# Value products of an attention kernel taken for two key blocks at a time

### Which function is being tuned?

```python
qkv = x @ qkv_w.T + qkv_b                       # (8, 1024, 3 * 768), x after the group norm
bias = rel_h_attn[..., :, None] + rel_w_attn[..., None, :]
scores = jnp.einsum('bnqd,bnkd->bnqk', q, k) * scale + bias
attn = jax.nn.softmax(scores, axis=-1)
out = jnp.einsum('bnqk,bnkd->bnqd', attn, v)
return out @ proj_w.T + proj_b                  # and x is added to it
```

### What was edited?

`values` is called for two key blocks, one behind the other. This happens in steps 2, 4 and 6 and in the first step of the next pair, instead of for one block in every step; the wait for `raw_out`, which guards `ps_o`, moves with the first of them from step 1 to step 2. The number of products and their order among themselves are as before.

```diff
--- before.py
+++ after.py
@@ -898,6 +898,11 @@
                                               start=(kb == 0), stop=(kb == KB - 1))
                 mm.then_inc(pv_done, 1)
 
+            def value_blocks(n, s, kb):
+
+                values(n, s, kb - 1)
+                values(n, s, kb)
+
             def denominators(n):
 
                 if before(n, NIT - 3):
@@ -942,7 +947,7 @@
                 if more:
                     offsets(n + 2, (0,))
                 if positive(n):
-                    values(n - 1, 1 - s, KB - 1)
+                    value_blocks(n - 1, 1 - s, KB - 1)
                 scores(n, s, 0, 0, 2)
                 if more:
                     offsets(n + 2, (1, 2))
@@ -964,9 +969,10 @@
                         offsets(n + 2, (3,))
                     scores(n, s, i // 3, kb, i % 3)
                 tile(6)
-                if kb == 1 and positive(n):
+                if kb == 2 and positive(n):
                     pe.wait_ge(raw_out, n)
-                values(n, s, kb - 1)
+                if kb % 2 == 0:
+                    value_blocks(n, s, kb - 1)
                 if kb == 1 and positive(n):
                     denominators(n - 1)
                 tile(7)
@@ -978,7 +984,7 @@
                 for kb in range(1, KB):
                     step(n, s, kb)
             pairs(pe, pair)
-            values(NIT - 1, 1, KB - 1)
+            value_blocks(NIT - 1, 1, KB - 1)
             denominators(NIT - 1)
```

### What does the profiler show before the change?

The page is one execution under the profiler, slowest core; times in us unless marked ns, Lnnn a source line. Parts: engine busy times, 40 slices in busy tenths (PEclk is TensorE's granted clock), DMA queues, the critical chain, the costliest instruction groups (busy, mean ns, idle before and its releaser), DMA issues. The chain is left out here.

```text
span 4231.5 us, 54056 instructions
## 1 busy us (share of the span) xinstructions
PE 4076.2 (96%) x17552; PEld 2765.7 (65%) x17552; DVE 2391.7 (57%) x2840; ACT 1760.6 (42%) x1908; POOL 1143.8 (27%) x446
## 2 busy tenths in 40 slices
PE   6999999999979999999999999999999999997999
PEld 6888898888855555555555555555555555556887
DVE  4222212222127777777777777777777777763332
ACT  3212121121135555555555555555555555541111
POOL 1000000000013444444444444444444444440000
PEclk9999999999989999999999999999999999998999
DMA  5333323333254444444444444444444444424554
GB/s 197 134 114 127 142 99 141 136 131 114 98 152 100 117 124 119 120 119 120 119 120 119 120 119 120 119 120 119 120 120 120 119 120 119 122 64 175 207 188 154
DMA packets 446018, 540.51 MB, mean 128 GB/s; under 512 B 237870, under 2 KB 288046, under 8 KB 444812
## 3 DMA queue, kind: packets, MB, share of 16 engines
q1 hardware_dynamic: 445964, 539.79, 44.5%
HBM read 312.02 MB, written 227.26 MB: 127 GB/s over the span
## 5 line engine op out<-in xcount | busy, mean ns | idle before, releaser
L744 DVE TENSOR_REDUCE half_max<-aux 128x1 f32<-128x512 f32 x1504 | 1008.0, 684 | 516.6 <-PE aux L862 515.1
L694 ACT ACTIVATE prob<-ps_s 128x1024 f32<-128x1024 f32 x768 | 782.1, 1025 | 882.3 <-PE ps_s L886 880.1
L632 POOL TENSOR_TENSOR prob_sum<-prob_sum,prob 128x1024 f32<-128x1024 f32 x288 | 684.7, 2378 | 633.6 <-ACT prob L694 626.3
L897 PE MATMUL ps_o<-prob,v 128*64 128x512 f32 x3072 | 743.6, 605 | 0.0
L862 PE MATMUL aux<-k_hi,q_hi 128*128 128x512 f32 x1504 | 598.4, 423 | 10.8 <-DVE half_max L744 10.3
L765 DVE TENSOR_TENSOR prob_sum<-prob_sum,prob 128x1024 f32<-128x1024 f32 x288 | 521.7, 1811 | 22.8 <-ACT prob L694 14.4
L886 PE MATMUL ps_s<-q_hi,k_hi 128*128 128x512 f32 x1536 | 501.6, 408 | 19.2 <-ACT prob L694 19.2
L886 PE MATMUL ps_s<-q_max,k_lo 128*128 128x512 f32 x1536 | 483.7, 396 | 0.0
L886 PE MATMUL ps_s<-q_lo,k_hi 128*128 128x512 f32 x1536 | 479.0, 393 | 0.0
L862 PEld LDWEIGHTS aux<-k_hi,q_hi 128*128 128x128 f32 x1504 | 263.3, 187 | 326.3 <-issue 190.7
L346 PE MATMUL ps_qkv<-x_hi,w_hi 128*128 128x512 f32 x1152 | 450.0, 391 | 9.2 <-issue 9.2
(11 more groups left out here) (84 smaller groups left out, 4926.8 us busy)
## 6 DMA issues: line engine op xcount, KB each, us to landing
rel_d<-offs SPq DMA_DIRECT2D x96, 512.0 KB, 2.9
q_hi_d<-out_slots SPq DMA_DIRECT2D x96, 256.0 KB, 2.1
q_lo_d<-out_slots SPq DMA_DIRECT2D x96, 256.0 KB, 2.4
k_hi_d<-out_slots SPq DMA_DIRECT2D x96, 256.0 KB, 2.1
k_lo_d<-out_slots SPq DMA_DIRECT2D x96, 256.0 KB, 2.3
v_d<-out_slots SPq DMA_DIRECT2D x128, 192.0 KB, 2.1
qp<-q_hi_d SPq DMA_DIRECT2D x48, 512.0 KB, 6.3
qp<-q_lo_d SPq DMA_DIRECT2D x48, 512.0 KB, 7.9
```

The source lines that it names most:

```text
L632: nc.gpsimd.tensor_tensor(prob_sum[:, 0, :], prob_sum[:, 0, :], prob[:, 0, kb % SLOTS, :], ALU.add).then_inc(sums[0], 1)
L694: nc.scalar.activation(prob[:, e, kb % SLOTS, :], ps_s[:, e, :], ACT.Exp).then_inc(exp_done, 1)
L744: nc.vector.reduce_max(half_max[:, t:t + 1], aux[:, (t % 2) * HALF:(t % 2 + 1) * HALF], AX_X).then_inc(max_done, 1)
L897: mm = nc.tensor.matmul(ps_o[own[e], cols], v[s][:, kb, own[e]], prob[:, e, kb % SLOTS, cols], start=(kb == 0), stop=(kb == KB - 1))
```

### How long did it take before?

| | before |
|---|---|
| median of three runs | 4232.72 us |
| span of the profiled execution | 4231.5 us |
| TensorE busy (PE) | 4076.2 us, 96% |
| VectorE busy (DVE) | 2391.7 us, 57% |
| ScalarE busy (ACT) | 1760.6 us, 42% |
| GpSimd busy (POOL) | 1143.8 us, 27% |
| PE busy from 2403.31 to 2456.22 us (one pair) | 51.60 of 52.91 us |
| DVE busy in the same stretch | 40.35 us |
| granted TensorE clock from 1410 to 3560 us | 1.00 |
| row maximum of a tile on DVE (L744) | 684 ns mean, x1504 |
| wait of the denominators (L912) for ACT's copy (L651), 1400 to 3600 us | 32.7 us, x42 |
| wait of the scores (L886) for the exponentials (L694), same stretch | 14.6 us, x42 |
| wait of the tiles (L862) for the row maxima (L744), same stretch | 7.1 us, x40 |

### Did it help?

Change in run time: +6.6%.

The changed kernel takes 4513.42 us (median of four runs, 4510.44 to 4516.76) against 4232.74 us: ratio 1.0662, 95% interval 1.0647 to 1.0677, or 281 us more. The profiled execution spans 4511.6 us.

What follows compares the result with a forecast made beforehand. TensorE's fixed order was taken to bound the attention stage (a pair 52.9 us, 51.6 busy). Terms summed to 5.3 us a pair, over some 46 pairs 245 us, giving 4475 us, between 4405 and 4525, slower by 5.7%.

Steps and rivals of the forecast that it cites:

- Steps 3 and 5 stay as long without their group, less 0.1 us, and steps 2, 4 and 6 grow by 1.6, 1.5 and 1.4 us: Attention stage, between tiles: VectorE's add and reduction set the stretches, so groups removed save nothing; doubled ones cost 1.4 to 1.6 us each.
- the sum: Forecast loss per pair of heads on TensorE's path: 1.7 + 1.6 + 1.5 + 1.4 - 0.1 - 0.75 = 5.3 us.
- the 3.90 us: Time from the place-6 tile to the next step's place-2 tile before the change (2423.88 to 2427.78), said to be set by VectorE.
- The first step grows by 1.7 us and step 1 loses nothing: A pair's start: the denominators already wait 0.77 us for ScalarE's copy and would wait some 2.6; the first step gains 1.7 us.
- Step 7 gives back 0.75 us: End of a pair: the transpose, at 2445.50 before, need only follow VectorE's last reduction, ending at 2444.65; 0.75 us less.
- Four merges save about 1 us a pair: Gain on TensorE from values' groups run straight behind one another: about 1 us a pair, most of a 1.4 us bound.
- The prediction's own price for a second group: Estimated TensorE time of a values' group straight behind another: 1.7 us, where one alone holds it 1.87 us.
- The outcome on the other side: VectorE and ScalarE run ahead, covers not needed, 1 us or more by pair remains: about 4180 us; chance of faster 0.04.

### Why was the prediction right in direction and close in size, and where it missed?

**The main cause of the 281 us is lost cover.** TensorE runs its instructions in a fixed order, and the eight value products of a key block, 1.87 us long, stood where the next instruction would otherwise wait for another engine. Moving such a group away saves little or nothing there, and it costs 1.71 us where it is put. With only the two merges in the middle made (blocks 2 and 3 in step 4, blocks 4 and 5 in step 6) the kernel took 4356.9 us, 123 us more than before, and TensorE's wait for VectorE's row maxima rose from 10.3 to 119.5 us. With VectorE's adds cut to 16 of 1024 columns in the fully changed kernel that wait fell to 20.5 us. The two stretches that had lost their group then took 2.55 and 2.72 us instead of 3.61 and 3.77; in the kernel before, with its groups there, they took 3.69 us with the short adds and 3.69 and 3.77 us with the whole ones.

- *Steps 3 and 5 stay as long without their group, less 0.1 us, and steps 2, 4 and 6 grow by 1.6, 1.5 and 1.4 us.* The stretches around the ends of steps 3 and 5 went from 3.69 to 3.61 us and stayed at 3.77 us; those around the ends of steps 2, 4 and 6 grew by 1.59, 1.55 and 1.36 us. With the middle merges alone a pair grew from 52.78 to 55.43 us, 2.65 us, where the sum has 2.8. Held, with a slip in the reading: the 3.90 us that the prediction worked from were of the end of step 4, whose group stays, and that VectorE already set the stretch is true of steps 4 and 5 but not of step 3, which the short adds left at 3.69 us in the kernel before.
- *The first step grows by 1.7 us and step 1 loses nothing, since the denominators then wait some 2.6 us for ScalarE's copy.* The wait was 2.6 us, and from the first step's group to the denominators a pair takes 12.33 instead of 10.74 us, 1.60 us more. With ScalarE's copies shortened in both kernels, the distance between them fell from 281 to 190 us. Held.
- *Step 7 gives back 0.75 us, since the transpose (of the row maxima) can start at once when VectorE's last maximum is there.* It gave back 0.81 us: with the last merge made beside the middle ones, the stretch from step 6's group to the transpose is 9.03 instead of 9.84 us. But from the transpose to the next group 3.04 us pass instead of 2.54. This 0.49 us was not in the sum: behind a wait, the scores after the transpose start 0.4 to 0.8 us after it, where they had started at 0.08 us; with the last merge undone, wait and delay are both gone. So the last merge cost 66 us (1.4 us a pair) where the sum had 1.7 - 0.75 = 0.95 us.
- *Four merges save about 1 us a pair.* Each saved 0.16 us (3.58 against 2 x 1.87 us), 0.64 us in all. The prediction's own price for a second group, 1.7 instead of 1.87 us, makes 0.7 us and not 1. The sum had used the 1.7 us, and 3.58 - 1.87 = 1.71 us was measured, so the overstated gain did not enter it.
- *The clock.* The step that failed by omission: a wait was priced by its length alone. In 16 of 47 pairs the granted clock fell to its lower level while the denominators ran, just behind the 2.6 us wait; on average the stretch behind them grew by 0.55 us, 25 us in all. With the first merge undone the wait was 0.8 us again, no pair showed a dip, and the kernel took 4423.3 us. With all merges kept and ScalarE's copies shortened, the wait was 0.2 us, and no pair showed one either.

The sum was 5.3 us a pair (its terms make 5.35) and 5.97 us were measured. The clock (0.55) and the slow start behind the transpose (0.49) were missing in it, and the other stretches came out 0.4 us cheaper than forecast, so that part of the closeness is errors that cancel. The attention stage was called about half of the span; 48 pairs of 52.8 us are 60% of 4231.5 us, but the sum went by pairs and did not use this. The outcome on the other side, that VectorE and ScalarE would run ahead and leave only a gain of 1 us a pair, did not come: both work on what TensorE has just delivered. VectorE's idle time ahead of the row maxima, waiting for tiles, rose from 515 to 812 us, and ScalarE's ahead of the exponentials, waiting for scores, from 880 to 1161 us.

### What carries over to other kernels?

Before work is moved along a busy engine's fixed order, ask at each place it leaves what the instruction behind it waits for: if another engine's chain ends no earlier, the place gets hardly shorter and the move costs nearly its whole length where the work lands. Gathering like work saved only 0.16 us of 3.74 here, so it pays only where the cover isn't needed. A wait on TensorE that grows past what the kernel had before should be priced with a possible clock dip behind it, and after any edit the granted clock should be looked at before two times are compared.

### What did the runs show of the hardware?

- **A dip of the clock can hide a gain.** With VectorE's adds cut short, the changed kernel lost 2.10 us a pair of waits but gained only 56 us in all, as the dips behind the unchanged 2.6 us wait became more frequent (42 of 47 pairs instead of 16, with a granted clock of 0.52 to 0.77 while the denominators ran). In the changed kernel the dips come at every fourth pair, and three times also in three pairs running; what decides whether a pair has one stays open.
- **VectorE's short add waited for GpSimd.** The changed kernel with the cut adds: timeline of VectorE,

```profile
2525.11 0.85 DVE L765 TENSOR_TENSOR prob_sum<-prob_sum,prob 128x16 f32<-128x16 f32 x1
...
2530.32 1.34 DVE L765 TENSOR_TENSOR prob_sum<-prob_sum,prob 128x16 f32<-128x16 f32 x1
...
2552.26 0.37 DVE L765 TENSOR_TENSOR prob_sum<-prob_sum,prob 128x16 f32<-128x16 f32 x2
```

and of GpSimd:

```profile
2523.55 2.38 POOL L632 TENSOR_TENSOR prob_sum<-prob_sum,prob 128x1024 f32<-128x1024 f32 x1 [2.00 <-ACT prob L694]
...
2529.26 2.37 POOL L632 TENSOR_TENSOR prob_sum<-prob_sum,prob 128x1024 f32<-128x1024 f32 x1 [0.22 <-POOL q_lo L476]
```

  The same 16-column add takes 0.17 us where GpSimd is not adding (mean of 76; the two at 2552.26 come as a GpSimd add ends) and 0.85 and 1.34 us where it is; both times it ends 0.03 us after GpSimd's add does (2525.96 and 2525.93; 2531.66 and 2531.63). The Trainium skill, "SBUF — State Buffer", section "Who interferes with whom", says that a `tensor_tensor` of VectorE with both inputs in SBUF contends with GpSimd's reads; these rows agree. It is why the cut shortened an add only from 1814 to 806 ns on average. It also bears on the main cause: a whole add of 1024 columns takes 1.22 us where GpSimd is not at work (mean of 74 in the changed kernel) and 2.02 us where it is (mean of 214), and it is such an add that the tiles wait for.
- **After a wait, TensorE was slow to go on.** In the changed kernel every second transpose, those at the end of a loop iteration, was followed by 0.45 us put down to issue, 9.5 us over 21 times in the whole kernel, which the kernel before does not show. That a full queue had covered the loop's branch there before was not tested.
